# A graph attention layer on one core: GpSimd's norms as wide operations, unread matmuls at the start, and all upper blocks scored by VectorE in a new order

**Profile.** How to read it: one execution, slowest core, us unless ns; L and a number is a source line. 1 busy time by engine, 2 the same in 40 slices (tenths; PEclk the granted TensorE clock), 3 DMA queues, 4 the chain that set the end, 5 groups by cost and what they waited for, 6 DMA issues and landing times.

```text
span 403.8 us, 8256 instructions
## 1 busy us (share of the span) xinstructions
PE 366.4 (91%) x3094; PEld 297.3 (74%) x3094; DVE 297.2 (74%) x600; ACT 306.8 (76%) x361; POOL 47.8 (12%) x94
## 2 busy tenths in 40 slices
PE   0588689889999999999999999999999999999980
PEld 0355569778788888788888888888888888888860
DVE  4875866999899999887857665766656666565782
ACT  1575856988888988889888889889698696977840
POOL 0870350200400300202000002002000000000000
PEclk9998969999999999999999999999999999999995
DMA  8996799999997869996576576667667595901021
GB/s 225 409 409 213 241 333 346 365 340 360 318 389 253 289 208 313 361 297 215 183 249 199 178 240 220 199 183 241 207 210 223 157 309 160 284 2 52 2 80 53
DMA packets 82871, 96.03 MB, mean 238 GB/s; under 512 B 3344, under 2 KB 70032, under 8 KB 82832
## 3 DMA queue, kind: packets, MB, share of 16 engines
q1 hardware_dynamic: 82400, 95.43, 71.4%
q10 hardware_dynamic: 432, 0.07, 0.1%
HBM read 93.39 MB, written 2.10 MB: 236 GB/s over the span
## 4 chain that ended last, share of the span: by engine, by line
PE 83%; ACT 5%; issue 4%; DVE 3%; DMA 2%; POOL 1%; POOLq 0%; DVEq 0%
PE ps L700 42%; PE ps L682 30%; PE ps L716 6%; PE ps L617 2%; DMA slots<-in_adj 2%; ACT high L581 2%; PE ps L610 1%; DVE low L802 1%; ACT product_T L504 1%; PE ps L627 1%; PE ps L670 1%; ACT hT L516 1%; ACT mask L584 1%; ACT hw L526 0%; ACT u_wide L520 0%
## 5 line engine op out<-in xcount | busy, mean ns | idle before, releaser
L802 DVE TENSOR_TENSOR low<-ps,high 128x1024 fp32r<-128x1024 f32 x128 | 156.0, 1222 | 70.9 <-ACT high L581 69.2
L581 ACT ACTIVATE high<-ps 128x1024 fp32r<-128x1024 f32 x128 | 131.0, 1024 | 52.9 <-PE ps L682 52.7
L682 PE MATMUL ps<-ident,slots 128*128 128x128 f32 x1088 | 146.1, 278 | 4.7 <-DVE low L802 3.8
L584 ACT ACTIVATE mask<-high 128x1024 int8<-128x1024 f32 x128 | 135.4, 1058 | 4.0
L682 PEld LDWEIGHTS ps<-ident,slots 128*128 128x128 f32 x1088 | 117.3, 141 | 5.7 <-DVE low L802 4.1
L700 PE MATMUL ps<-high,G_high 128*128 128x512 f32 x256 | 112.4, 439 | 2.2 <-DVE G_low L857 2.2
L700 PE MATMUL ps<-low,G_high 128*128 128x512 f32 x256 | 101.6, 397 | 0.0
L700 PE MATMUL ps<-high,G_low 128*128 128x512 f32 x256 | 101.2, 395 | 0.0
L793 DVE SCALAR_TENSOR_TENSOR selected<-slots,u_wide 128x512 bf16<-128x512 f32 (+1 forms) x100 | 80.1, 842 | 8.5 <-issue 7.0
L716 PEld LDWEIGHTS ps<-cols,mask 128*128 128x128 fp8e4 x1088 | 36.8, 96 | 35.8 <-issue 34.6
L700 PEld LDWEIGHTS ps<-low,G_high 128*128 128x128 f32 x256 | 48.4, 189 | 11.4
(11 more groups left out here) (80 smaller groups left out, 156.4 us busy)
## 6 DMA issues: line engine op xcount, KB each, us to landing
slots<-in_adj SPq DMA_DIRECT2D x170, 512.0 KB, 5.7
product_T<-in_x SPq DMA_DIRECT2D x4, 512.0 KB, 6.6
x_out<-in_x SPq DMA_DIRECT2D x8, 256.0 KB, 5.7
out<-x_out SPq DMA_DIRECT2D x8, 256.0 KB, 2.5
W_aug<-in_L_gnn_W ACTq DMA_DIRECT2D x1, 64.0 KB, 2.8
a_sb<-in_L_gnn_a ACTq DMA_DIRECT2D x2, 0.5 KB, 4.8
```

What stands on the lines that cost most here:

```text
L581: nc.scalar.activation(high[:, s, :], ps[:, pair:pair + 2, :].rearrange("p b n -> p (b n)"), ACT.Copy).then_inc(first_read, 1)
L584: nc.scalar.activation(mask[:, s, :], high[:, s, :].bitcast(FP32), ACT.Sign).then_inc(act_masked, 1)
L682: tr = nc.tensor.transpose(ps[:, pair + j, to:to + P], chunk_block(stage, j, k), ident[:, :])
L802: nc.vector.tensor_tensor(low[:, s, :], ps[:, pair:pair + 2, :].rearrange("p b n -> p (b n)"), high[:, s, :].bitcast(FP32), ALU.subtract). ...
```

**Timings so far.**

| what | before |
|---|---|
| median of 3 runs | 405.31 us (404.7 to 408.64) |
| the profiled execution's own time | 405.56 us |
| its span | 403.8 us |
| TensorE (PE) busy | 366.4 us, 91% |
| ScalarE (ACT) busy | 306.8 us, 76% |
| VectorE (DVE) busy | 297.2 us, 74% |
| GpSimd (POOL) busy | 47.8 us, 12% |
| HBM traffic | 96.03 MB, mean 238 GB/s |
| chain that ended last | PE 83%, ACT 5%, issue 4%, DVE 3% |

**Task.**

```python
def _layernorm(x, axis=-1, eps=1e-05):
    m = jnp.mean(x, axis=axis, keepdims=True)
    v = jnp.var(x, axis=axis, keepdims=True)
    return (x - m) / jnp.sqrt(v + eps)
...
def reference(x, adj, L0_gnn_W, L0_gnn_a):
    import jax
    import jax.numpy as jnp

    def _L0_gnn_ref(h, node_adj, edge_adj, W, a):
...
        hw = h @ W
        pos = (node_adj > 0).astype(hw.dtype)
        neg = (node_adj < 0).astype(hw.dtype)
        h_plus = pos @ hw
        h_minus = neg @ hw
        a1, a2 = (a[:F_OUT], a[F_OUT:])
        e_plus = jax.nn.leaky_relu((h_plus @ a1 + h_minus @ a2)[:, 0], ALPHA)
        e_minus = jax.nn.leaky_relu((h_minus @ a1 + h_plus @ a2)[:, 0], ALPHA)
        scores = jnp.where(edge_adj > 0, e_plus[None, :], NEG_INF)
        scores = jnp.where(edge_adj < 0, e_minus[None, :], scores)
        attn = jax.nn.softmax(scores, axis=1)
        h_prime = attn * edge_adj @ hw
        return h_prime
    h = jnp.maximum(_layernorm(x, axis=-1), 0.0)
    x = x + _L0_gnn_ref(h, adj, adj, L0_gnn_W, L0_gnn_a)
    return x
```

**Modification.** GpSimd's norms of a group of 4 tiles are two operations of 128 x 512 (subtract the mean, multiply by the inverse deviation) in place of four of 128 x 128, and GpSimd takes groups 1, 2, 3, 5, 6 and 7; ScalarE keeps 0 and 4. TensorE begins with 26 matmuls of `ones` by `ones` whose result nobody reads, while it would wait for `ident` and W. In the start, the transposes and `widen_u` come earlier and `project` of groups 2 to 7 later. The four "m" stages' loads are gone, and blocks 13, 14, 15 and 24 are scored by VectorE; there are 85 loads of 1 MB before and after, in another order. TensorE turns 64 blocks in place of 68. PRODUCTS, VECTOR_ORDER and G_BEFORE_CHUNK are new. The waits for the stores move from the end of the main path to behind the test of the flag.

```diff
--- before.py
+++ after.py
@@ -70,32 +70,31 @@
 
 
 LOADS = """
-s040:0 k00:1 k01:2 s042:3 d022:4 d020:5 s041:6 s043:7 m15:4 l10:5 m14:0 d162:3 m13:6 k11:1 k12:7
-l20:5 d160:3 l21:0 m24:4 d262:6 b25:5 k23:3 l30:0 k22:4 d360:6 d260:5 l31:2 l32:1 d362:0 l41:2 k34:5
-l40:1 k44:6 b35:4 l42:0 l50:7 k33:2 l43:1 l51:4 k45:0 l53:1 d460:2 d462:3 k55:1 l61:2 l54:7 b57:3
-l52:4 k56:7 l60:3 l62:6 l65:4 l63:5 k66:3 l71:2 l76:1 l64:5 k67:4 l05:6 l70:2 l75:0 l72:2 l73:5
-l74:2 l16:1 k77:0 l06:2 l02:3 l03:5 l17:2 l04:6 l14:4 l07:2 l35:6 l27:5 l15:1 l37:0 l26:7 l25:3
-l57:1 l13:2 l24:3 l46:4 l47:5 l36:3
+k00:0 s042:1 k01:2 d020:3 d022:4 s040:5 s041:6 s043:7 k12:3 s143:4 k11:1 l10:5 l20:6 b13:7 s140:5
+s141:4 l21:0 k23:2 s142:7 l30:5 k22:4 s240:7 s243:0 s242:7 s241:6 l31:0 l32:1 d360:7 b35:5 l42:6
+l40:0 k33:1 l41:7 k34:4 d362:5 l50:3 l43:7 l52:6 d462:5 k44:0 l51:7 l53:5 d460:2 k55:1 k45:3 b57:2
+l60:6 l54:7 k56:5 l65:2 l61:7 l70:0 l63:3 l74:7 l64:0 l62:4 l03:2 k67:3 k66:0 l71:6 l72:1 l73:4
+l06:6 l05:7 k77:4 l75:1 l76:0 l37:1 l02:0 l24:2 l36:6 l35:4 l07:0 l15:3 l16:0 l26:7 l04:0 l13:1
+l17:3 l25:1 l14:0 l46:3 l27:7 l47:2 l57:3
 """
 
 
 
 PRODUCTS = """
-00 10 14 15 13 20 21 24 01 11 30 31 32 22 12 41 40 42 43 33 23 53 50 51 54 44 52 34 60 61 55 63 65
-62 71 45 70 64 72 76 75 74 66 73 06 05 67 17 04 03 16 77 56 02 15 07 25 14 27 24 26 47 35 36 13 46
-37 57
+10 00 01 21 20 11 30 31 32 22 12 41 42 40 43 23 33 50 52 51 53 54 44 45 61 70 34 65 63 64 60 55 62
+71 74 73 72 66 75 76 03 06 77 02 67 07 05 16 37 15 13 04 17 26 24 46 14 56 36 27 57 35 47 25
 """
 
 
 
 VECTOR_ORDER = """
-SSSSSSSS SSSSSSSS ELLGSLSL PSSSSSSL PELGLSLS SSSLPLSL SPLLSLPS LSELLSGS LSLSPLLS LPSLSPLL SLSLSELS
-GLSLSLLP SLSPLLSL PSLSELSL GSLSLLSL SLPSLLPL LPELGPLL SLSLLPLL PLLLSSLL LPLLPLLP LLPLLPEL GLLLLSSL
-LLPLLPLL PELGLLLP LLPLLPOL LLPLLLPL LPLLPOLP LLPLLLPL LPOLPLLL LLLLPLLP OLLLPLLL PLLPOLPL OOPO
+SSSSSSSS SSSSSSSS ESSGSLSL SLSPLLSL SLSSSSSS ESSGSSSS PLLSLSSL SPLLSLPS ELLSGSLS LLSLPSLS PLLSLPSL
+SLSELLGS LSLSLLPS LSPLLSLP LSSELLGS LSLSLSLS LSLLPELG LLLPLLPL LPLLPLLL SSLLSSLL LPLLPLLP ELGLLLLS
+SLLLPLLP LLLLPELG LLLPLLPL LPOLPLLL OLPLLPLL LPLLLLPL LPLLPOLL LPLLLPLL PLLPOLPL LPLLLPLL POLPLOOP O
 """
 
 
-G_BEFORE_CHUNK = (2, 12, 25, 36, 47, 57, 79, 91)
+G_BEFORE_CHUNK = (0, 7, 16, 28, 39, 47, 69, 83)
 
 
 X_AGAIN_AFTER = 44
@@ -213,6 +212,7 @@
         ident = sb("ident", [P, P])
         ones = sb("ones", [P, P])
         flag = sb("flag", [P, 1], INT32)
+        stored = [ctx.enter_context(nc.semaphore(f"stored{s}")) for s in range(OUTS)]
     return S
 
 
@@ -304,6 +304,7 @@
         warm_ready = sem("warm_ready")
         ident_zero = sem("ident_zero")
         const_ready = sem("const_ready")
+        ones_ready = sem("ones_ready")
         wT_done = sem("wT_done")
         wT_copied = sem("wT_copied")
         wa_done = sem("wa_done")
@@ -312,6 +313,7 @@
         var_ready = sem("var_ready")
         std_ready = sem("std_ready")
         norm_ready = sem("norm_ready")
+        centred = sem("centred")
         xn_ready = [sem(f"xn_ready{g}") for g in range(NG)]
         hT_done = sem("hT_done")
         hT_copied = sem("hT_copied")
@@ -345,9 +347,9 @@
         row_bad = sem("row_bad")
         all_bad = sem("all_bad")
         x_again = [sem(f"x_again{s}") for s in range(OUTS)]
-        stored = [sem(f"stored{s}") for s in range(OUTS)]
-
-        NORM_POOL = (1, 3, 6, 7)
+        stored = S.stored
+
+        NORM_POOL = (1, 2, 3, 5, 6, 7)
 
         FREE_QUAD = 1
 
@@ -417,25 +419,27 @@
                         load_x_again(output)
             for output in stores:
                 store(output)
-            for s in range(OUTS):
-                sp.wait_ge(stored[s], 16 * len(outputs[s::OUTS]))
 
         @block.gpsimd
         def _(pool):
             nc.gpsimd.memset(ident[:, :], 0.0).then_inc(ident_zero, 1)
-            nc.gpsimd.memset(ones[:, :], 1.0).then_inc(const_ready, 1)
+            nc.gpsimd.memset(ones[:, :], 1.0).then_inc(ones_ready, 1)
             pool.wait_ge(ident_zero, 1)
             nc.gpsimd.affine_select(out=ident[:, :], in_=ident[:, :], compare_op=ALU.not_equal, fill=1.0,
                                     base=0, pattern=[[-1, P]], channel_multiplier=1).then_inc(const_ready, 1)
             nc.gpsimd.memset(units[:, :], MASK_UNIT)
             for g in NORM_POOL:
                 pool.wait_ge(norm_ready, 1 if (g + 1) * GRP <= HALF else 2)
-                for t in range(g * GRP, (g + 1) * GRP):
-                    done = nc.gpsimd.tensor_scalar(xn[:, t, :], xn[:, t, :], mv[:, t, 0:1], rstd[:, t:t + 1],
-                                                   ALU.subtract, ALU.mult)
-                done.then_inc(xn_ready[g], 1)
-
-            pool.wait_ge(const_ready, 2)
+                tiles = slice(g * GRP, (g + 1) * GRP)
+                nc.gpsimd.tensor_tensor(xn[:, tiles, :], xn[:, tiles, :],
+                                        mv[:, tiles, 0].unsqueeze(2).to_broadcast([P, GRP, F]), ALU.subtract)\
+                    .then_inc(centred, 1)
+                pool.wait_ge(centred, NORM_POOL.index(g) + 1)
+                nc.gpsimd.tensor_tensor(xn[:, tiles, :], xn[:, tiles, :],
+                                        rstd[:, tiles].unsqueeze(2).to_broadcast([P, GRP, F]), ALU.mult)\
+                    .then_inc(xn_ready[g], 1)
+
+            pool.wait_ge(ones_ready, 1)
 
             def split_u(h):
 
@@ -533,37 +537,32 @@
             act.wait_ge(wa_done, 1)
             nc.scalar.activation(W_aug[:, F:F + 2], ps[:, 7, 0:2], ACT.Copy).then_inc(wa_copied, 1)
             act.wait_ge(wa_copied, 1)
-            act.wait_ge(const_ready, 2)
+            act.wait_ge(ones_ready, 1)
             nc.scalar.activation(wa_wide[:, :], ones[:, :], ACT.Copy, scale=W_aug[:, F:F + 1]).then_inc(wa_widened, 1)
             copy_hT(0)
-            normalize(2, range(0, 2))
+            copy_hT(1)
             root(1)
             copy_u(0)
-            copy_hT(1)
-            normalize(2, range(2, GRP))
+            copy_hT(2)
             copy_u(1)
-            copy_hT(2)
             copy_hT(3)
+            copy_u(2)
             normalize(4)
-            copy_u(2)
             copy_u(3)
+            copy_hT(4)
             copy_hw(0)
-            copy_hw(1)
-            normalize(5)
-            copy_hT(4)
             copy_hT(5)
             copy_u(4)
+            copy_hT(6)
             copy_u(5)
-            copy_hT(6)
+            copy_hw(1)
+            copy_hT(7)
             copy_u(6)
-            copy_hw(2)
-            copy_hT(7)
-            copy_hw(3)
             copy_u(7)
 
             act.wait_ge(warm_ready, 2)
             nc.scalar.activation(warm[:, 1:2], warm[:, 0:1], ACT.Exp)
-            for g in range(4, NG):
+            for g in range(2, NG):
                 copy_hw(g)
 
             for q in range(QUADS + 1):
@@ -596,7 +595,11 @@
 
         @block.tensor
         def _(pe):
-            pe.wait_ge(const_ready, 2)
+
+            pe.wait_ge(ones_ready, 1)
+            for _ in range(26):
+                nc.tensor.matmul(ps[:, 7, 0:P], ones[:, :], ones[:, :], start=True, stop=True)
+            pe.wait_ge(const_ready, 1)
             pe.wait_ge(w_loaded, 48)
             nc.tensor.transpose(ps[:, 6, 0:F], W_aug[:, 0:F], ident[:, :]).then_inc(wT_done, 1)
             pe.wait_ge(wT_copied, 1)
@@ -629,27 +632,25 @@
                 mm.then_inc(hw_done, 1)
 
             transpose_xn(0)
+            transpose_xn(1)
             pe.wait_ge(wa_widened, 1)
             widen_u(0)
-            transpose_xn(1)
+            transpose_xn(2)
             widen_u(1)
-            transpose_xn(2)
             transpose_xn(3)
             widen_u(2)
             widen_u(3)
             project(0)
+            transpose_xn(4)
             project(1)
-            transpose_xn(4)
             transpose_xn(5)
             widen_u(4)
+            transpose_xn(6)
             widen_u(5)
-            transpose_xn(6)
+            transpose_xn(7)
             widen_u(6)
-            project(2)
-            project(3)
-            transpose_xn(7)
             widen_u(7)
-            for g in range(4, NG):
+            for g in range(2, NG):
                 project(g)
 
             pe.wait_ge(u_wide_copied, NG)
@@ -961,6 +962,9 @@
         @block.sync
         def _(sp):
             with sp.If(flagged(sp)):
+
+                for s in range(OUTS):
+                    sp.wait_ge(S.stored[s], 16 * len(range(s, T // QT, OUTS)))
                 sp.dma_start(x_sb[:, :, :], x_rows[:, :, :]).then_inc(g_x, 16)
                 with sp.Fori(0, T) as i:
                     sp.wait_ge(g_rowused, i + 1)
```

**Predicted.** TensorE was taken to bound the kernel from about 78 us, waiting for scores before. TensorE's end at 393 us against 394.4 us, plus about 1.5 us from store waits, made 3 us less than 405.3: 402.5 us, between 396 and 409.5 us.

**Effect.** New time over old: 1.0175, so slower.

The changed kernel takes 412.29 us (410.59 to 412.64) against 405.17 us of the kernel before: ratio 1.0175, 95% interval 1.0131 to 1.022. It is 7 us slower, where 402.5 us was forecast. The experiments ran in other rounds, in which the kernel before took 406.57 us (406.03 us for the last two); the ratios given with them are to these times. The profiled execution took 412.26 us, with a span of 410.5 us.

What follows compares the result with a forecast made beforehand.

Steps and rivals of the forecast that it cites:

- Row 0 is scored 6 us earlier: VectorE's start: without 7 us of waits for u_wide, row 0's 16 pieces end near 39.5 us, not 45.5 us.
- G of quad 1 at 73.5 us: VectorE's scoring up to quad 1: its G, ready at 75.9 us before, comes at about 73.5 us.
- TensorE idles some 15 us for it: TensorE before G of quad 1: only four stages (blocks 10 and 00) can be multiplied ahead, so it idles some 15 us.
- 388 us plus 5 us from there: TensorE from 73.5 us: 124 stages of 2.52 us and outputs end at 388 us; waits and lower clock add 5 us.
- The four blocks take 11.4 us off TensorE as a ceiling, mostly not realized: TensorE's transposes and mask matmuls: four blocks fewer save at most 11.4 us, mostly spent where it would wait for G.
- The store waits give back 1.5 us: End of the kernel: moving the store waits behind the flag's test gives back about 1.5 us.

**Why the prediction was wrong.**

The forecast was 402.5 us, between 396 and 409.5 us, and the kernel took 412.29 us, against 405.17 us before. The step that failed is the time at which G of quad 1 is ready: 73.5 us by the forecast, 86.0 us measured. The largest part of that is a wait that the forecast put at nothing.

**The main cause, which the forecast did not see.** The new order puts block 10 first on TensorE, and TensorE runs its instructions in order, with the transpose of row 0's maximum behind the first two transposes of adj. The load of block 10 had to wait for a slot that row 0's scoring still used; it was issued at 41.0 us and landed near 47.4 us. TensorE waited 9.8 us for it, and VectorE, which had scored row 0 at 43.4 us, stood idle for 7.39 us until the maximum came. G of quad 0 and all behind it moved by that. With the maximum put ahead of those transposes, and nothing else changed, the kernel took 405.64 us; with the load of block 10 earlier in the list and in a slot that comes free earlier, it took 405.44 us. Two ways of removing the wait each give back 6.7 to 6.9 us, nearly all of the 7.1 us by which the change is slower. The forecast took the order of work between the engines from the list for VectorE, and did not ask what stands in front of the maximum in TensorE's own queue, nor when that block's load could be issued.

**"Row 0 is scored 6 us earlier": the direction was right, the size was not.** It came at 43.4 us, 2.1 us earlier than the 45.5 us of before, and not at 39.5 us. The waits for `u_wide` went, as forecast. But six of VectorE's scoring operations of 512 columns took 1.51 to 1.52 us in place of 0.69 us while GpSimd ran its wide norms of two tensor inputs, 5.0 us in sum (6 x 0.83 us). The Trainium skill, "SBUF — State Buffer", section "Who interferes with whom", says that a VectorE instruction with two SBUF inputs contends with a GpSimd instruction that reads SBUF. The traces agree for both forms of the norms, and differ in who pays. Beside GpSimd's tensor_tensor VectorE's operations took 1.52 us. With the old norms put back (and the maximum first), VectorE's operations took 0.68 to 0.77 us beside GpSimd's tensor_scalar, but GpSimd's norms took 1.92 us each and not 0.78 us. So the wide norms are no loss: in that run VectorE waited 5.65 us for `u_wide` and the kernel took 406.38 us, no less than the 405.64 us.

**"G of quad 1 at 73.5 us": it came at 86.0 us.** The 12.5 us between are the two misses above, 7.39 us and 3.9 us, and 1.2 us of smaller ones; among these, two scoring pieces of row 2 stood between the scores of row 1 and `G_low`, which began 3.2 us after the scores and not 1.8 us. With the maximum first it came at 77.8 us. The forecast's own terms do not give 73.5 us either: 75.9 us of before, less 6 us, plus 7 us for six more scoring pieces and 1.2 us for one more `low`, is 78.1 us. The 4.6 us less have no term. What can stand for them is VectorE's waiting between the scores of row 0 and G of quad 1, some 9 us in the kernel before and 1.9 us with the maximum first.

**"TensorE idles some 15 us for it": it waited 14.0 us.** That step was right, and so was its reason: in the new list only blocks 10 and 00 stand ahead of the first product that needs G of quad 1, and the stages that filled this time before are gone. The wait stayed 14.0 us with the maximum first. When VectorE's scores of three of the moved blocks were cut to 16 columns, it fell only to 11.9 us and the kernel from 405.64 to 402.55 us, so VectorE's own time for these blocks is worth about 3 us.

**"388 us plus 5 us from there": right.** The forecast had 319.5 us from G of quad 1 to TensorE's end. It was 319.5 us, from the first product with that G at 86.1 us to 405.6 us. The 5 us stood for waits and a lower clock; the first stage and the transposes behind it took 4.5 us and not 2.5 us at the lower clock, and later stages waited some 1.8 us in all.

**"The four blocks take 11.4 us off TensorE as a ceiling, mostly not realized": the ceiling was too high, the rest is right and now sized.** The 11.4 us are busy times, which overlap. In the kernel before, such stages follow each other every 1.11 us, so the eight take 8.9 us. With the old lists and the new start, the kernel took 397.32 us. With the same lists and the four blocks' stages and loads left out it took 393.57 us. So they cost 3.75 us on the path, and TensorE's waits for `low` and for loads grew by 4.3 us when they were gone. In these lists, moving the four blocks' scores to another engine could gain no more than 3.75 us, even if it cost nothing there. The new lists cost 8.3 us even with the maximum first (405.64 against 397.32 us).

**"The store waits give back 1.5 us": under-sized.** In the profiles the time from VectorE's last operation to the end fell from 7.4 to 2.8 us, by 4.6 us. SyncE's waits at the end, 1.9 us for the last stores and 3.6 us where the main path ends, shrank to 0.3 us each. It was not run alone. The new start and this together gave 9 us against the kernel before, which the new lists turned into a loss of 7 us.

Put together, by the terms of the forecast: 402.5 us, plus 12.5 us for G of quad 1, less 3.1 us for the store waits, is 411.9 us, against 412.29 us measured.

Open in part is where the 8.3 us between the new and the old lists come from. The profiles place them: with the new lists and the maximum first, G of quad 1 is ready at 77.8 us and TensorE ends 319.7 us later; with the old lists it is ready at 70.4 us and TensorE ends 318.8 us later. So 7.4 of the 8.3 us are the later G. In front of it VectorE has 16 scoring pieces and not 8, and waited only 1.9 us, against 5.7 us with the old lists. Cutting the scores of three blocks gave back 2.4 us of the 7.4 us, and then a load of row 1 set the time. What the wait for G costs could also be made smaller on TensorE: block 20 needs only G of quad 0, but stands behind blocks 01 and 21, which need that of quad 1. That order was not run.

**What to carry to other kernels.**

A small step on the path of everything (here a 0.4 us transpose of a maximum) must not stand in an engine's queue behind work that waits for a load; read, for each such step, what is in front of it on the same engine and when the last of that can start. Work that fills a wait costs less than its busy time: leave it out once, before moving it to an engine that is busy at that time. And when a large rewrite has parts that touch different stages, time the parts alone, as here a gain of 9 us was hidden behind a loss.

**What the runs showed of the hardware.**

GpSimd's tensor_tensor of 128 x 512 and VectorE's scalar_tensor_tensor of 128 x 512 from SBUF slowed each other: 1.52 us and not 0.69 us on VectorE, 1.37 to 1.49 us and not 1.04 us on GpSimd. With GpSimd's tensor_scalar of 128 x 128 it was GpSimd that lost: eight took 15.4 us beside VectorE's scoring and 6.3 us ahead of it, and VectorE's operations of 512 columns grew by at most 0.09 us. VectorE's batch norm statistics, with one input, took the same 3.2 us for 16 beside either.

TensorE stood idle from 37.7 to 47.4 us in the changed kernel, and its granted clock was 0.50 from 45 to 60 us, so 1.2 GHz and not 2.4 GHz: 16 transposes took 3.64 us there, and 1.91 us in the kernel before, where the granted clock was 1.00. The windows of TensorE in the changed kernel (stretch, length, busy and count, granted clock, DMA share, GB/s):

```profile
45.00:60.00 15.00, 5.51 (x24) 0.50 0.76 266
60.00:77.00 17.00, 12.13 (x93) 0.90 0.72 228
77.00:100.00 23.00, 13.91 (x103) 0.71 0.79 271
100.00:150.00 50.00, 49.14 (x428) 1.00 0.96 330
```

The Trainium skill, "TensorE: Matmul & The Clock Gate", Part 1, says that the gate follows how busy the engine has been recently; the clock fell again in the stretch with the 14.0 us wait (0.71) and was full afterwards, which agrees. The 26 unread matmuls at the start ran from 1.1 to 9.1 us. Behind them, the first pair of matmuls for `u_wide` took 2.04 us, at 15.8 us, and the second 1.21 us, at 18.5 us; in the kernel before the first two pairs took 2.05 and 2.08 us, at 16.3 and 19.9 us. So the full rate came earlier, but not for the first work. How much of that is due to the unread matmuls was not run alone.
